# Negated maxima and reciprocals of two stacked attention layers: from TensorE broadcasts to 32x32 transposes on VectorE and small DMAs

## The chip, the core and the metric

The kernel runs on one core of a Trainium2 chip. The metric is the time of one execution on the device, in microseconds (us). The median of three runs of the kernel before is 2790.26 us.

## What is computed

The input x has 4 images of 256 channels and 64 x 64 = 4096 positions, in 32-bit floats. Two attention layers follow one another, here cut to what matters:

```python
# layer 0, for each image, xf is [256, 4096]
q = Wq @ xf + bq[:, None]; k = Wk @ xf + bk[:, None]; v = Wv @ xf + bv[:, None]
scores = einsum('bci,bcj->bij', q, k)        # 4096 x 4096
attn = softmax(scores, axis=1)               # over i
out = gamma * einsum('bcn,bnm->bcm', v, attn) + xf
# layer 1, on the result
theta = conv1x1(x, theta_w, theta_b)                   # 4096 queries
phi = maxpool2(conv1x1(x, phi_w, phi_b))               # 1024 keys
attention = softmax(einsum('nid,ndj->nij', theta, phi), axis=-1)
g = maxpool2(conv1x1(x, g_w, g_b))
out = gamma * conv1x1(einsum('ncj,nij->nci', g, attention), out_w, out_b) + x
```

## The kernel before

An image goes through phase 0 (layer 0) and phase 1 (layer 1). Each phase takes the 4096 queries in 8 chunks of 512 columns (`CH`), and each chunk walks over the keys in tiles of 128: 32 tiles in phase 0, 8 tiles in phase 1. So there are 4 x (256 + 64) = 1280 tiles. In a tile TensorE multiplies keys by queries into a score bank (`scores`, line 798, one matmul of 512 columns, three tiles ahead); ScalarE takes the exponential twice (`exps`, lines 505 and 508, the second rounded to the matmul type); GpSimd forms the rest of the rounding (`split_prob`, line 446); TensorE multiplies the values by the probabilities in three parts (`attend`, lines 821, 824 and 825, for two halves of the channels in phase 0 and one in phase 1); VectorE adds the probabilities up for the denominators (`add_prob`, line 637).

The softmax maximum of a query must be subtracted before the exponential. It is put into the score matmul as two more rows of the queries, against rows of ones in the keys. To find it, the scores are also computed the other way round, queries on the partitions: a job `ST` is a matmul of 512 columns (line 861) and a maximum over them on VectorE (`maximum`, line 675). Phase 0 needs 32 such jobs for the next chunk, phase 1 needs 8. After the last one VectorE negates and splits the maximum (lines 681, 683 and 684) into `nm_wide`. The job `M` turns it into rows: four matmuls against the identity on TensorE (line 866), and a copy of the rows into `queries` on VectorE (line 694). The next chunk's first `scores` waits for it.

The denominators: job `D1` sums over the partitions with matmuls (line 870) and VectorE takes the reciprocal (line 698). Job `D2` broadcasts the reciprocal over all partitions with matmuls against the identity (line 874, eight in the trace), and VectorE scales the chunk's output `osb` with it (line 707 in phase 0, two operations; line 716 in phase 1, one). In phase 0 GpSimd adds the input afterwards (job `N`, line 465). In phase 1 `Z` multiplies by the output weights (line 878), ScalarE scales (line 584) and GpSimd adds (job `ZA`, line 471). Between chunks the attention result is copied out of its bank: by ScalarE (`copy_o`, line 519) and, in phase 0, by VectorE for the second half (line 649); the next chunk's first `attend` waits for both.

The order of every engine is written out ahead by `make_plan`: each job is put at a tile and a place in that tile (1: before the tile's first `attend`, 2: after it, 3: at its end). TensorE follows the places; VectorE, ScalarE and GpSimd take the jobs of a tile in the same order after (or before) their own work for the tile, and a job's wait blocks all that is behind it on its engine. Banks: X0 and X1 are two spare banks of the accumulation memory, Y the second attention bank, free in phase 1. A bank is used again when its reader has freed it. While an image is in phase 1, the projections (`K0`, `V0`) and first maxima of the next image are computed as well; GpSimd forms their `XL` (line 455). SyncE only stores and loads the x chunks.

## Time and profile before

| | before |
|---|---|
| median of 3 runs | 2790.26 us (2786.15 to 2792.42) |
| profiled execution: its time | 2785.08 us |
| profiled execution: its span | 2783.3 us |
| mean granted TensorE clock | 0.984 |
| TensorE busy | 2693.6 us (97%) |
| VectorE busy | 2004.2 us (72%) |
| ScalarE busy | 1745.2 us (63%) |
| GpSimd busy | 1956.3 us (70%) |
| DMA | 85.03 MB, mean 31 GB/s |

Busy time of TensorE counts matmuls that overlap: the records last about 0.4 us each while one starts every 0.23 us. What a matmul costs is therefore read from the distance of starts. Times of one execution (2783.3 us of span, 2785.08 us in all) stand 5 us below the median of the runs.

### The profile page before, as it was taken

To read this page: it belongs to the slowest core of one execution; us is meant where nothing else is said; L and a number is where in the kernel's file an instruction comes from. 1 tells how busy PE (TensorE), PEld (TensorE's weight loads), DVE (VectorE), ACT (ScalarE), POOL (GpSimd) and SP (SyncE) were. 2 spreads that over 40 slices of the span, in tenths; PEclk is the share of its full clock that TensorE was granted. 3 is DMA by queue.
4 is the path that set the end of the run, shared out by engine and by line. 5 is a ranking of instruction groups with operands and counts; after the bars stand their busy time and mean duration, and the time that the engine had idled before them with its cause. 6 is when DMAs were issued, how large, how long until landed. Compare 5 with 4: busy or idle time off the path is not lost.

```text
span 2783.3 us, 39336 instructions
## 1 busy us (share of the span) xinstructions
PE 2693.6 (97%) x12260; PEld 2159.1 (78%) x12260; DVE 2004.2 (72%) x3303; ACT 1745.2 (63%) x3171; POOL 1956.3 (70%) x1544
## 2 busy tenths in 40 slices
PE   7999999999999999998999999999899999999988
PEld 5788888877688888887778888888767888888866
DVE  7677777767767777776776777777676777777665
ACT  5566666666756666666765566666676666666657
POOL 3677777767767767776786767777577677777768
PEclk9999999999999999999999999999999999999989
DMA  2000000012110000001211000000121000000011
GB/s 86 1 16 24 16 24 16 16 39 69 61 38 16 24 16 16 16 16 38 69 65 35 24 16 16 16 16 16 46 76 61 16 16 16 16 16 16 16 46 61
DMA packets 43194, 85.03 MB, mean 31 GB/s; under 512 B 2672, under 2 KB 2800, under 8 KB 42992
## 3 DMA queue, kind: packets, MB, share of 16 engines
q1 hardware_dynamic: 35360, 68.17, 7.2%
q10 hardware_dynamic: 7632, 14.36, 1.8%
q8 instruction: 104, 1.70, 0.3%
q14 instruction: 98, 0.80, 0.1%
HBM read 48.96 MB, written 33.55 MB: 30 GB/s over the span
## 4 chain that ended last, share of the span: by engine, by line
PE 87%; DVE 4%; issue 3%; ACT 3%; POOL 2%; DMA 0%; POOLq 0%; ACTq 0%; DVEq 0%
PE o_ps L821 18%; PE o_ps L824 18%; PE o_ps L825 18%; PE s_ps L798 10%; PE aux L861 9%; PE aux L835 2%; PE aux L874 2%; PE aux L870 2%; DVE mx L675 2%; PE aux L895 1%; POOL prob_l L446 1%; PE aux L839 1%; PE aux L878 1%; ACT queries L530 1%; PE o_ps L861 1%
## 5 line engine op out<-in xcount | busy, mean ns | idle before, releaser
L446 POOL TENSOR_TENSOR prob_l<-prob,prob_h 128x512 fp32r<-128x512 f32 x1280 | 1640.6, 1289 | 717.4 <-ACT prob_h L508 706.0
L505 ACT ACTIVATE prob<-s_ps 128x512 f32<-128x512 f32 x1280 | 767.3, 599 | 819.8 <-PE s_ps L798 817.2
L675 DVE TENSOR_REDUCE mx<-aux 128x1 f32<-128x512 f32 x1103 | 760.7, 690 | 424.0 <-PE aux L861 419.0
L821 PE MATMUL o_ps<-prob_h,vh 128*128 128x512 f32 x2304 | 926.8, 402 | 0.5 <-ACT prob_h L508 0.4
L824 PE MATMUL o_ps<-prob_l,vh 128*128 128x512 f32 x2304 | 904.6, 393 | 1.4 <-POOL prob_l L446 1.3
L825 PE MATMUL o_ps<-prob_h,vl 128*128 128x512 f32 x2304 | 903.1, 392 | 0.0
L637 DVE TENSOR_TENSOR acc<-prob,acc 128x512 f32<-128x512 f32 x1216 | 836.4, 688 | 26.8 <-ACT prob L505 11.4
L508 ACT ACTIVATE prob_h<-s_ps 128x512 fp32r<-128x512 f32 x1280 | 762.1, 595 | 0.0
L798 PE MATMUL s_ps<-queries,keys 128*128 128x512 f32 x1280 | 524.3, 411 | 17.9 <-DVE queries L694 10.8
L824 PEld LDWEIGHTS o_ps<-prob_l,vh 128*128 128x128 f32 x2304 | 436.7, 190 | 97.7 <-POOL prob_l L446 5.0
L825 PEld LDWEIGHTS o_ps<-prob_h,vl 128*128 128x128 f32 x2304 | 434.6, 189 | 99.7
L821 PEld LDWEIGHTS o_ps<-prob_h,vh 128*128 128x128 f32 x2304 | 438.5, 190 | 94.4 <-ACT prob_h L508 3.4
L861 PE MATMUL aux<-keys,queries 96*128 96x512 f32 x1103 | 442.8, 401 | 14.2 <-ACT zc L584 5.1
L798 PEld LDWEIGHTS s_ps<-queries,keys 128*128 128x128 f32 x1280 | 245.7, 192 | 86.7 <-DVE queries L694 23.5
L861 PEld LDWEIGHTS aux<-keys,queries 96*128 96x128 f32 x1103 | 208.1, 189 | 77.0 <-DVE mx L675 15.9
L675 DVE TENSOR_REDUCE mx<-o_ps 128x1 f32<-128x512 f32 x159 | 109.2, 687 | 62.9 <-PE o_ps L861 62.3
L634 DVE COPY acc<-prob 128x512 f32<-128x512 f32 x64 | 44.3, 692 | 103.8 <-ACT psums L527 101.8
L455 POOL TENSOR_TENSOR xl<-xa,xh 128x512 fp32r<-128x512 f32 x72 | 92.1, 1285 | 24.9 <-ACT xh L546 24.9
L455 POOL TENSOR_TENSOR xl<-xp,xh 128x512 fp32r<-128x512 f32 x56 | 71.6, 1286 | 54.0 <-ACT xh L546 54.0
L465 POOL TENSOR_TENSOR xa<-osb,xa 128x512 f32<-128x512 f32 x64 | 83.2, 1303 | 20.9 <-DVE osb L707 20.9
L861 PE MATMUL o_ps<-keys,queries 96*128 96x512 f32 x159 | 83.6, 526 | 5.2 <-DVE mx L675 4.0
L471 POOL TENSOR_TENSOR xa<-zc,xa 128x512 f32<-128x512 f32 x64 | 83.1, 1300 | 6.0 <-ACT zc L584 4.8
...
## 6 DMA issues: line engine op xcount, KB each, us to landing
xa<-x SPq DMA_DIRECT2D x32, 512.0 KB, 3.7
spill<-xa SPq DMA_DIRECT2D x32, 512.0 KB, 2.7
xa<-spill SPq DMA_DIRECT2D x32, 512.0 KB, 3.7
y<-xa SPq DMA_DIRECT2D x32, 512.0 KB, 2.7
xp<-x ACTq DMA_DIRECT2D x26, 512.0 KB, 3.7
xp<-x SPq DMA_DIRECT2D x2, 512.0 KB, 9.1
...
```

The costliest lines, as they stand in the source:

```text
L446: nc.gpsimd.tensor_tensor(out=prob_l[:, i, :], in0=prob[:, i, :], in1=prob_h[:, i, :].bitcast(f32), op=ALU.subtract).then_inc(pl_ready, 1)
L455: nc.gpsimd.tensor_tensor(out=xl[r % 2][:, k, :], in0=src[:, k, :], in1=xh[r % 2][:, k, :].bitcast(f32), op=ALU.subtract).then_inc(xl_read ...
L465: nc.gpsimd.tensor_tensor(out=xa[slot][:, k, :], in0=osb[:, k, :], in1=xa[slot][:, k, :], op=ALU.add).then_inc(x1_ready, 1)
L505: nc.scalar.activation(prob[:, i, :], s_ps[s][:, :], ACT.Exp).then_inc(p_ready, 1)
L508: nc.scalar.activation(prob_h[:, i, :], s_ps[s][:, :], ACT.Exp).then_inc(ph_ready, 1)
L637: nc.vector.tensor_tensor(out=acc[:, :], in0=prob[:, i, :], in1=acc[:, :], op=ALU.add).then_inc(acc_done, 1)
L675: ins = nc.vector.tensor_reduce(out=dst, in_=bank[:, :], axis=AX.X, op=ALU.max)
L798: mm(s_ps[h % SRING][:, :], keys[l][:, t * P:(t + 1) * P], queries[:, q_slot(l, b, n), :], start=True, stop=True).then_inc(s_full, 1)
L821: mm(o_ps[ct][:, :], value(vh, l, t, ct), prob_h[:, i, :], start=t == 0, stop=False)
L824: mm(o_ps[ct][:, :], value(vh, l, t, ct), prob_l[:, i, :], start=False, stop=False)
L825: last = mm(o_ps[ct][:, :], value(vl, l, t, ct), prob_h[:, i, :], start=False, stop=t == KT[l] - 1)
L861: last = mm(dst[:, :], queries[0:R3, q_slot(l, b, c), sub * P:(sub + 1) * P], keys[l][0:R3, chunk(kc)], start=True, stop=True)
```

## The change

Most `M` and `D2` jobs lose their bank and their matmuls (59 of 64 each). The negated maxima go into the columns of `nm_cols`, the reciprocals into `r_cols`. One VectorE transpose in 32x32 blocks turns each. SyncE sends the maxima straight into the queries' rows with four DMAs of 128-byte pieces, and the reciprocals with four such DMAs into a row of HBM (`r_rows`), waits for them, and reads the row back broadcast to 128 partitions into `rb`. `D2` is now VectorE work alone, at tile 5 instead of 0 of the next chunk, and reads `rb`. With it the jobs after it move by 5 tiles in phase 0; in phase 1 `Z` goes from tiles 2 and 4 to 5 and 6. Maxima are laid anew over the tiles. SyncE follows the plan's order. The score matmuls take 98 partitions instead of 128.

```diff
-                put(g, 1, on(Job("D2", *prev, 0), X1))
+                put(g + 5, 1, Job("D2", *prev, 0))
 ...
-                put(g + 28, 1, on(Job("M", 0, b, n + 1, 0), X1))
+                steps = sorted(([(0, 1, X0), (0, 1, X1)] + [(t, 3, X0) for t in range(1, 25)]
+                         + [(t, 1, X1) for t in (7, 8, 9, 23, 24, 25)]), key=lambda e: e[:2])
+                for i, (t, place, at) in enumerate(steps):
+                    put(g + t, place, maxima(0, b, n + 1, i // SUBS, i % SUBS, at))
+                put(g + 27, 1, Job("M", 0, b, n + 1, 0))
 ...
-                put(g, 1, on(Job("D2", *prev, 0), X0))
+                put(g + 5, 1, Job("D2", *prev, 0))
                 for k in range(CT):
-                    put(g + 2 + 2 * k, 3, on(Job("Z", *prev, k), X0))
-                    put(g + 3 + 2 * k, 3, Job("ZA", *prev, k))
+                    put(g + 5 + k, 3, on(Job("Z", *prev, k), X0))
+                    put(g + 6 + k, 1 + 2 * k, Job("ZA", *prev, k))
                 if n + 1 < NCH:
-                    put(g + 1, 1, on(Job("M", 1, b, n + 1, 0), Y))
+                    put(g, 1, Job("M", 1, b, n + 1, 0))
 ...
                 for s in range(SUBS):
                     put(g + s, 3, maxima(1, b, 1, 1, s, X0))
-                put(g + 4, 3, on(Job("M", 1, b, 1, 0), X0))
+                put(g + 5, 1, Job("M", 1, b, 1, 0))
 ...
+                elif name == "M" and job in ROW_OF:
+                    i = ROW_OF[job]
+                    sp.wait_ge(nm_turn, i + 1)
+                    row = queries[NM, q_slot(l, b, c), :].bitcast(f32).rearrange("h (s i r) -> h s i r", i=SUBS, r=DK)
+                    for q in range(SUBS):
+                        sp.dma_start(row[:, :, q, :], nm_turned[q * DK:q * DK + 2 * SUBS, :]).then_inc(nm_in, 16)
+                elif name == "D1" and Job("D2", l, b, c, 0) in ROW_OF:
+                    i = ROW_OF[Job("D2", l, b, c, 0)]
+                    sp.wait_ge(r_turn, i + 1)
+                    out = r_rows[row].rearrange("(s i r) -> s i r", i=SUBS, r=DK)
+                    for q in range(SUBS):
+                        sp.dma_start(out[:, q, :], r_turned[q * DK:q * DK + SUBS, :]).then_inc(r_out, 16)
+                    sp.wait_ge(r_out, 16 * SUBS * (i + 1))
+                    wait(sp, scaled, i)
+                    sp.dma_start(rb[:, :], r_rows[row:row + 1, :].broadcast_to([P, CH])).then_inc(r_in, 16)
 ...
+                    nc.vector.transpose(out=nm_turned[:, :], in_=nm_cols[:, :].bitcast(f32)).then_inc(nm_turn, 1)
 ...
+                        nc.vector.transpose(out=r_turned[:, :], in_=r_cols[:, :]).then_inc(r_turn, 1)
 ...
                             nc.vector.scalar_tensor_tensor(
                                 out=osb[:, ct, :], in0=osb[:, ct, :], scalar=cols[:, COL_G0:COL_G0 + 1],
-                                in1=bank[:, :], op0=ALU.mult, op1=ALU.mult).then_inc(
+                                in1=recip[:, :], op0=ALU.mult, op1=ALU.mult).then_inc(
```

Not shown: in phase 1 the maxima of the chunk after the next go from tiles 4 to 7 to tiles 0, 5, 6 and 7, those of the next image from tiles 2, 3, 5 and 6 to 0 to 3, and two value projections of the next image move by two to three tiles.

## Rows read from the trace of the kernel before

**Rows 1.** The page: busy time by engine, and the chain's shares by engine.
```profile
PE 2693.6 (97%) x12260; PEld 2159.1 (78%) x12260; DVE 2004.2 (72%) x3303; ACT 1745.2 (63%) x3171; POOL 1956.3 (70%) x1544
...
PE 87%; DVE 4%; issue 3%; ACT 3%; POOL 2%; DMA 0%; POOLq 0%; ACTq 0%; DVEq 0%
```
**Rows 2.** Windows table: a phase 0, two phase 1 chunks, the last phase 1.
```profile
core 0: us, PE busy (x) PEld busy (x) DVE busy (x) ACT busy (x) POOL busy (x), PEclk, DMA share, GB/s
140.00:550.00 410.00, 410.00 (x1841) 334.77 (x1840) 301.41 (x491) 253.25 (x468) 295.25 (x232) 1.00 0.06 19
...
708.65:726.06 17.41, 16.34 (x74) 11.30 (x73) 14.80 (x27) 12.85 (x23) 12.55 (x11) 1.00 0.18 62
726.06:739.44 13.38, 13.13 (x62) 9.42 (x61) 10.53 (x20) 10.94 (x21) 11.70 (x10) 1.00 0.24 79
...
2683.00:2749.00 66.00, 64.91 (x304) 48.29 (x305) 51.04 (x95) 53.85 (x101) 62.47 (x51) 1.00 0.22 73
```
**Rows 3.** Timeline, TensorE, M and a phase 0 boundary (start, length, line).
```profile
321.79 0.56 PE L866 MATMUL aux<-ident_r,nm_wide 128*128 128x128 f32 x4
322.19 0.45 PE L821 MATMUL o_ps<-prob_h,vh 128*128 128x512 f32 x1
322.47 0.40 PE L824 MATMUL o_ps<-prob_l,vh 128*128 128x512 f32 x1
...
329.45 0.39 PE L798 MATMUL s_ps<-queries,keys 128*128 128x512 f32 x1
329.68 1.05 PE L874 MATMUL aux<-ident,rsum 128*128 128x128 f32 x8
330.49 0.48 PE L821 MATMUL o_ps<-prob_h,vh 128*128 128x512 f32 x1
330.80 0.39 PE L824 MATMUL o_ps<-prob_l,vh 128*128 128x512 f32 x1
```
**Rows 4.** Timeline, VectorE, the same boundary.
```profile
328.99 0.18 DVE L698 RECIPROCAL rsum<-aux 128x4 f32<-128x4 f32 x1
329.65 0.69 DVE L649 COPY osb<-o_ps 128x512 f32<-128x512 f32 x1 [0.48 <-PE o_ps L825]
...
330.85 1.40 DVE L707 SCALAR_TENSOR_TENSOR osb<-osb,cols,aux 128x512 f32<-128x512 f32 x2
```
**Rows 5.** Timeline, TensorE, VectorE and GpSimd in regular tiles of phase 0.
```profile
757.55 0.40 PE L861 MATMUL aux<-keys,queries 96*128 96x512 f32 x1
...
759.39 0.40 PE L861 MATMUL aux<-keys,queries 96*128 96x512 f32 x1
...
757.99 0.69 DVE L675 TENSOR_REDUCE mx<-aux 128x1 f32<-128x512 f32 x1 [1.77 <-PE aux L861]
...
761.22 1.27 POOL L446 TENSOR_TENSOR prob_l<-prob,prob_h 128x512 fp32r<-128x512 f32 x1 [0.55 <-ACT prob_h L508]
...
762.27 0.69 DVE L637 TENSOR_TENSOR acc<-prob,acc 128x512 f32<-128x512 f32 x1
763.06 1.29 POOL L446 TENSOR_TENSOR prob_l<-prob,prob_h 128x512 fp32r<-128x512 f32 x1 [0.57 <-ACT prob_h L508]
```
**Rows 6.** Timeline, VectorE with both inputs in SBUF, and GpSimd beside it.
```profile
160.55 1.29 POOL L446 TENSOR_TENSOR prob_l<-prob,prob_h 128x512 fp32r<-128x512 f32 x1 [1.94 <-ACT prob_h L508]
...
162.31 0.34 DVE L654 SCALAR_TENSOR_TENSOR keys<-ppool,cols,keys 32x128 fp32r<-32x128 f32 x1
...
595.84 2.51 POOL L455 TENSOR_TENSOR xl<-xp,xh 128x512 fp32r<-128x512 f32 x2 [1.70 <-ACT xh L546]
...
597.57 0.92 DVE L654 SCALAR_TENSOR_TENSOR keys<-ppool,cols,keys 32x128 fp32r<-32x128 f32 x1
```
**Rows 7.** DMAs of the whole run, and one issue on SyncE's queue.
```profile
spill<-xa SPq DMA_DIRECT2D x32, 512.0 KB, 2.7
xa<-spill SPq DMA_DIRECT2D x32, 512.0 KB, 3.7
...
cols<-columns ACTq DMA_DIRECT2D x1, 4.5 KB, 6.5
...
338.21 0.37 SPq L415 DMA_DIRECT2D spill<-xa  x1
```
**Rows 8.** Timeline, a chunk boundary in the last phase 1.
```profile
2695.40 0.40 PE L798 MATMUL s_ps<-queries,keys 128*128 128x512 f32 x1
...
2695.56 0.18 DVE L698 RECIPROCAL rsum<-aux 128x4 f32<-128x4 f32 x1
```
**Rows 9.** Timeline, the first M within phase 1, image 0.
```profile
619.01 0.17 DVE L684 TENSOR_TENSOR nm_wide<-aux,nm_wide 128x4 fp32r<-128x4 f32 x1
...
622.69 0.50 PE L798 MATMUL s_ps<-queries,keys 128*128 128x512 f32 x1 [2.36 <-DVE queries L694]
```

More of the change, by code:

```diff
@@ L265 @@
 LAST_READ = []
+ROW_OF = {}
 for _job in job_order():
@@ L272 @@
         LAST_READ.append(Job("G1", 1, _job.b, _job.c, 0) if _job.l else Job("V0", 0, _job.b, _job.c, 1))
+    if _job.name in ("M", "D2") and _job not in BANK:
+        ROW_OF[_job] = sum(j.name == _job.name for j in ROW_OF)
     if _job.name in ("K0", "V0", "K1Q", "K1K", "T1"):
@@ L865, in entry @@
                     for s in range(SUBS):
[L866 removed]
+                        last = mm(dst[0:R3 + 2, s * P:(s + 1) * P], nm_wide[:, s, :], ident_r[:, :], start=True, stop=True)
                 elif name == "D1":
```

157 lines of the change are left out of this document (104 added, 53 removed).

## The prediction

> **What bounds the kernel now.** I read the page first. TensorE is busy 97% of the span and holds 87% of the chain that ended last, the other engines 63 to 72% [rows 1]. A share over the whole run hides two regimes, so the windows table comes next. In phase 0 (140 to 550 us) TensorE has no gap at all, and GpSimd works 295 of 410 us, VectorE 301 [rows 2]. The reader should see there that time taken from TensorE in phase 0 is time taken from the kernel, as long as nothing takes its place. In phase 1 it is closer. A chunk of images 0 to 2 takes 17.41 us while the next image's projections run, and 13.38 us later on [rows 2]. GpSimd has 8 `prob_l`, 2 `ZA` and, with the projections, about 2 `XL` a chunk, each 1.29 us: 12.9 or 15.5 us. In the last image the five records a chunk of 66 us show GpSimd busy 62.5 us [rows 2], and some records are missing: there GpSimd is the bound (10 x 1.29 = 12.9 us), and nothing taken from TensorE helps.
>
> **What a removed matmul is worth.** Records of matmuls overlap, so I take distances of starts. `M`: from 321.79 to 322.19 is 0.40 us, and the next start comes 0.28 instead of 0.23 us later, 0.45 us in all [rows 3]. `D2`: 329.68 to 330.49 is 0.81 us, then 0.31 instead of 0.23, so 0.89 us [rows 3]. 59 of each go: 59 x 1.34 = 79 us. That is the gross sum, and most of what follows is what is lost of it.
>
> **Phase 0, TensorE.** 31 `D2` and 28 `M` lie here. `D2` was not only work: it covered the copy of the output bank. VectorE's copy runs from 329.65 to 330.34 [rows 4], and the next `attend` waits for it. Without `D2` two maxima stand in that place (2 x 0.23 us, work moved, not added), so TensorE is ready at 329.68 + 0.46 = 330.14 and waits until about 330.40: 0.26 us back, a gain of about 0.6 us a boundary. 31 x 0.6 + 28 x 0.45 = 31 us. Image changes (three) had a `D2` with a wait before it and give some 2 us more: 33 us.
>
> **Phase 0, VectorE.** Per chunk the copy of the maxima rows goes (0.70 us of its own kind), and two transposes of 128 x 32 come. Not in the trace; between a 128 x 4 reciprocal (0.18 us [rows 4]) and a 128 x 512 copy (0.69 us); I take 0.23, near the small end since 32 columns are near 4. The one for reciprocals fits the 0.48 us that VectorE idles ahead of the copy [rows 4]. `D2`'s two scalings (1.40 us [rows 4]) now stand in tile 5, ahead of that tile's maximum, with no `D2` matmuls to cover them. A maximum's matmul starts at 757.55, VectorE has read it at 757.99 + 0.69 = 758.68, and the next one wants the bank at 759.39 [rows 5]: 0.71 us of slack. VectorE idles about 0.54 us a tile besides, between the end of its add (762.27 + 0.69 = 762.96) and the next maximum (757.99 + 3 x 1.84 = 763.5). So 1.4 us in tile 5 just about fits (0.54 + 0.71 = 1.25 us, 0 to 0.15 us lost). I book 0.
>
> **The new shared resource.** `D2` used to read one operand from the accumulation banks. Now both `osb` and `rb` lie in SBUF. The trace has one operation of that kind, line 654 on `ppool` and `keys`. At 162.31, with GpSimd idle since 161.84, it takes 0.34 us; at 597.57, inside a pair of GpSimd operations that ends at 598.35, it takes 0.92 us and ends at 598.49 [rows 6]. So it waits until GpSimd is done. The Trainium skill, page "SBUF — State Buffer", section "Who interferes with whom", says that a VectorE instruction with two SBUF inputs contends with a GpSimd one that reads SBUF, for a port held exclusively through a whole instruction; by that rule the trace agrees, and this change is harmed by it. In phase 0 tile 5 VectorE would start scaling at 762.27 + 0.61 = 762.88, GpSimd's next starts at 763.06 [rows 5]: VectorE comes first and GpSimd waits, which phase 0 can bear (it works 1.29 of 1.84 us a tile and TensorE needs `prob_l` more than a tile later). What decides is the second scaling, see the first rival. I take it that VectorE runs both in one go: 0.
>
> **Transfers.** One issue on SyncE costs 0.37 us; four are 1.5 us [rows 7]. A small transfer is not in the steady trace: a store of 512 KB lands after 2.7 us, a load after 3.7, and 4.5 KB at the program's start after 6.5 [rows 7]. I take up to 2.7 and 3.7, since they are of the same queue in the same stretch, and keep 6.5 as the other end. Reciprocal to `rb`: 0.18 + 0.23 + 1.5 + 2.7 + 0.37 + 3.7 = 8.7 us. Phase 0 gives from 328.99 to five tiles of 1.84 us after 329.45, about 9.7 us: hidden. In the last phase 1 the reciprocal is at 2695.56 and the chunk begins at 2695.40, with tiles of 1.61 us [rows 8]: `D2` is wanted after 8 us, so 0 to 0.7 us late. The maxima there queue on SyncE behind the reciprocals' hop and a store: free about 2700.4, issued 2702.3, landed 2704 to 2705, wanted by `scores` at tile 5, about 2703.4: about 1 us late, partly covered since TensorE has 0.5 + 1.34 us to spare per chunk under GpSimd's bound. In images 0 to 2 tiles are 2 us and it is hidden.
>
> **Phase 1.** Images 0 to 2: chunks of 17.41 us could fall to 16.07, but GpSimd's 15.5 plus one wait of about 0.65 us for VectorE's `D2` makes 16.15: 1.25 us in each of 3 chunks. Chunks of 13.4 us fall to 12.9 + 0.65 = 13.5, no gain, those around 14 give 0.3. `Z` now follows `D2` in the same tile, and TensorE waits for VectorE there, 0.4 us a chunk (0 to 1.3 + 0.7). Per image 3.8 + 1 - 2.8 = 2 us, three images 6 us gained. Last image: 7 chunks x (0.6 for the port and 0.4 for the late maxima) = 7 us lost. The first `M` within a phase 1: before, from 619.01 + 0.17 to the scores at 622.69 are 3.5 us, in which TensorE idles 2.36 [rows 9]. After: 0.23 + 1.5 + 2.0 to 2.7, and three more maxima in tiles 0 to 3 on VectorE ahead of it; I book 2 us lost per image, 8 us. In the first chunk of phase 0 in images 1 to 3 a maximum stands behind `Z` on the same bank: 1 us each, 3 us.
>
> **Sum.** 33 - 3 + 6 - 8 - 7 = 21 us gained. 2785.1 - 21 = 2764; the profiled execution stands 5 us under the median of the runs, so 2769, rounded to 2768 us.
>
> **Rivals.** First, the port changes hands between the two scalings of phase 0. GpSimd has asked since 763.06 when the first ends at 763.6; it runs 1.29 us, the second scaling ends near 765.4 instead of 764.3, that tile's maximum follows, and TensorE's next maximum finds its bank taken: 1.0 us of wait in each of 29 chunks, 29 us. 2768 + 29 = 2797, slower than before. For it: the one case in the trace shows the wait to the very end of GpSimd's work, so a GpSimd operation is not interrupted. Against: no row shows GpSimd waiting, nor who gets the port when both want it. It decides once the second scaling starts over 0.3 us late. Second, no port cost for operations of this size: GpSimd is not delayed in phase 1 and `Z` finds `osb` ready; 21 + 7 x 0.6 + 3 x (2.8 + 3 x 0.65) = 21 + 18 = 39 us gained, 2750. Against it: the 0.92 us row. Third, the transfers are late: beyond 9.7 us in phase 0 VectorE stands at `D2`, behind it the maxima and the adds, and after 0.7 us TensorE stands too. At 6.5 us a hop the chain is 15.3 us and each chunk loses 5 us; at 4.5 us a hop about 1.6 us in phase 0 and 2 to 3 us in phase 1, 28 x 0.9 + 28 x 1.5 = 67 us, 2835. Half that lateness, only in phase 1, gives 2810, which I take for it. Fourth, the moved maxima do not fill the boundary and the gain of phase 0 is eaten by small waits: 2788.
>
> **How the numbers follow.** Forecast 2768: 0.40. Changing port 2797: 0.25. No port cost 2750: 0.15. Late transfers 2810 and above: 0.13. Fourth 2788: 0.07. A measurement of this kernel tells about 0.2% (5.6 us) from no change. Faster: 0.40 + 0.15 and a little of the first and fourth, 0.58. Same: 0.14. Slower: 0.28. The range goes from 2742 (second rival, with `Z` never waiting) to 2806 (first rival and some late transfers).
>
> **What would show it.** The line 874 and 866 groups shrink to 40 and 20 matmuls. In phase 0 a boundary should show a gap of about 0.26 us ahead of line 821, released by a copy. In tile 5 the two scalings should last about 0.74 us each, back to back, with GpSimd late; if the second lasts near 1.8 us and line 861 waits for line 675, it is the first rival. VectorE waiting for a DMA at `D2` is the third. In the last image chunks should be 13.5 us; 12.9 means that the port costs nothing. The prediction is wrong as a whole if phase 0 chunks do not get about 1 us shorter.

## The result and the profile after

The changed kernel takes 2889.89 us (median, 2882.71 to 2892.73) where the kernel before takes 2789.36 us beside it: 1.0356 times as long (95% interval 1.0343 to 1.037), 100 us slower. The profiled execution has a span of 2885.6 us and a mean granted clock of 0.971 (before: 2783.3 us, 0.984). This is the page of after, to be laid beside [rows 1]:

```profile
PE 2681.1 (93%) x11552; PEld 2098.0 (73%) x11552; DVE 2017.8 (70%) x3362; ACT 1743.6 (60%) x3171; POOL 1984.0 (69%) x1546
PE 78%; DVE 10%; issue 5%; ACT 3%; DMA 2%; SPq 1%; POOL 1%; ACTq 0%; POOLq 0%; DVEq 0%
```

TensorE's records are 708 matmuls fewer, but only 12.5 us of busy time (2693.6 to 2681.1), and its share of the chain fell from 87% to 78%. VectorE's rose from 4% to 10%, and DMA and SyncE's queue, with nothing before, now hold 3%. So waits took the place of work. Windows like those of [rows 2]: one of phase 0 in after, then the whole phase 1 of image 0 in the kernel before and in after:

```profile
140.00:550.00 410.00, 403.13 (x1749) 322.77 (x1748) 302.67 (x492) 249.69 (x461) 298.74 (x230) 1.00 0.07 21
```
```profile
605.31:748.24 142.93, 131.30 (x598) 97.17 (x598) 111.66 (x196) 101.81 (x183) 105.20 (x84) 0.95 0.18 60
```
```profile
608.40:771.25 162.85, 127.40 (x506) 90.82 (x506) 112.77 (x203) 101.33 (x182) 105.26 (x84) 0.91 0.19 61
```

Phase 0, where TensorE had no gap, now has 6.9 us of gaps in 410 us. In this phase 1 TensorE was idle for 12 of 143 us and is now idle for 35 of 163 us, and its granted clock fell from 0.95 to 0.91. The distances between the phases' first score matmuls, added up over the four images, say how much each phase lost (the last phase 1 is taken to the end of the program; a regular chunk is the mean of the second to the seventh chunk of each image):

| | before | after |
|---|---|---|
| phase 0, sum | 2164.1 us | 2185.3 us |
| phase 1, sum | 548.2 us | 629.6 us |
| a regular chunk of phase 0 | 64.29 us | 64.81 us |
| phase 1 by image | 142.9, 143.7, 143.3, 118.2 us | 162.8, 166.8, 164.5, 135.4 us |

So 21 us are lost in phase 0, where 33 - 3 were to be gained, and 81 us in phase 1, where 9 were to be lost.

**The boundary of phase 0**, after (compare [rows 3] and [rows 4]; start, length, engine, line):

```profile
329.21 0.18 DVE L767 RECIPROCAL r_cols<-aux 128x4 f32<-128x4 f32 x1
329.43 0.21 DVE L770 STREAM_TRANSPOSE r_turned<-r_cols 128x32 f32<-128x32 f32 x1
329.67 1.28 SPq L465 DMA_DIRECT2D r_rows<-r_turned  x4
330.02 0.69 DVE L706 COPY osb<-o_ps 128x512 f32<-128x512 f32 x1 [0.38 <-PE o_ps L906]
330.05 0.62 PE L942 MATMUL aux<-keys,queries 96*128 96x512 f32 x2
330.81 0.47 PE L902 MATMUL o_ps<-prob_h,vh 128*128 128x512 f32 x1
331.85 0.35 SPq L468 DMA_DIRECT2D rb<-r_rows  x1
```

`D2`'s matmuls are gone and two maxima stand in their place. The second starts 0.23 us after the first, so TensorE could go on at 330.05 + 2 x 0.23 = 330.51; the next `attend` starts at 330.81, once VectorE has copied the bank (330.71). The wait is 0.30 us. The reciprocals' chain runs as meant: the read back is issued 2.6 us after the reciprocal starts and lands 3.4 us later, at about 335.3, six us ahead of its use.

**Tile 5 of phase 0**, after (compare [rows 5]):

```profile
341.13 2.44 DVE L784 SCALAR_TENSOR_TENSOR osb<-osb,cols,rb 128x512 f32<-128x512 f32 x2
341.33 1.69 POOL L503 TENSOR_TENSOR prob_l<-prob,prob_h 128x512 fp32r<-128x512 f32 x1 [0.59 <-ACT prob_h L565]
343.50 0.68 DVE L732 TENSOR_REDUCE mx<-aux 128x1 f32<-128x512 f32 x1
344.23 0.50 PE L942 MATMUL aux<-keys,queries 96*128 96x512 f32 x1 [0.85 <-DVE mx L732]
```

The two scalings take 2.44 us together, not 1.40. GpSimd's operation, which starts 0.20 us after the first scaling, takes 1.69 instead of 1.29 us: it waits for that scaling. It ends at 343.02, and the second scaling, which needs 0.74 us, ends at 343.57: it ran from about 342.83, once GpSimd was nearly done. The maximum comes behind, and TensorE waits 0.85 us for its bank. The groups of lines 784 and 793:

```profile
L784 DVE SCALAR_TENSOR_TENSOR osb<-osb,cols,rb 128x512 f32<-128x512 f32 x56 | 68.4, 1262 | 0.0
L784 DVE SCALAR_TENSOR_TENSOR osb<-osb,cols,aux 128x512 f32<-128x512 f32 x8 | 5.6, 744 | 0.8 <-PE aux L955 0.8
L793 DVE TENSOR_TENSOR osb<-osb,rb 128x512 f32<-128x512 f32 x31 | 34.9, 1125 | 0.3 <-DMA rb<-r_rows 0.3
```

The same scaling takes 744 ns where its second input is a bank and 1262 ns on average where it is `rb`. The 56 come in pairs, and it is the second of each that pays (1.7 of 2.44 us). Line 793, in phase 1, had 683 ns before.

**Whom TensorE waits for**, after (total us, times, longest):

```profile
PE aux L959 <- DVE osb L793: 36.6, 22, 2.7
PE aux L942 <- DVE mx L732: 33.7, 40, 1.3
PE s_ps L879 <- DMA queries<-nm_turned: 28.5, 11, 4.3
PE o_ps L942 <- DVE nm_cols L746: 26.7, 19, 2.0
```

The second row is mostly tile 5 of phase 0 (23.9 us in 28 waits). The other three lie in phase 1 as it is measured here: `Z` behind `D2`, the first maximum of a chunk behind the negation that still reads its bank Y, and scores whose rows are not there. Of the 28.5 us for rows, 16.5 are the first `M` of each image (four waits of 4.1 to 4.3 us), 6.7 the first chunk of the next image (three), and only 5.3 all other chunks (four waits, all in the last image). In the kernel before, `Z` waits for VectorE 0.9 us in the whole run:

```profile
PE aux L878 <- DVE osb L716: 0.9, 1, 0.9
```

One place shows all three, a boundary of the last phase 1, after:

```profile
2791.58 2.59 SPq L459 DMA_DIRECT2D queries<-nm_turned  x4
...
2794.58 1.30 DVE L793 TENSOR_TENSOR osb<-osb,rb 128x512 f32<-128x512 f32 x1
2795.20 0.50 PE L879 MATMUL s_ps<-queries,keys 98*128 98x512 f32 x1 [1.33 <-DMA queries<-nm_turned]
2796.25 1.02 PE L959 MATMUL aux<-osb,wo 128*128 128x512 f32 x2
...
2802.04 1.28 SPq L465 DMA_DIRECT2D r_rows<-r_turned  x4
2803.02 0.16 DVE L746 TENSOR_TENSOR nm_cols<-o_ps,nm_cols 128x4 fp32r<-128x4 f32 x1
2803.24 0.50 PE L942 MATMUL o_ps<-keys,queries 96*128 96x512 f32 x1 [1.29 <-DVE nm_cols L746]
2805.07 2.77 SPq L459 DMA_DIRECT2D queries<-nm_turned  x4
```

The maxima's columns are turned at 2803.22 + 0.21 = 2803.43, but SyncE is waiting at that time for the reciprocals' first hop; it sends the read back first and issues the maxima's four DMAs from 2805.07, and they alone take 2.77 us of its queue. Each takes 611 ns at the median (292 ns for a reciprocals' write, 350 ns for the read).

**The clock.** TensorE's clock falls after stretches in which it idled, though not after each of them. Two pairs of windows of 3 us, around that boundary (columns as in [rows 2]):

```profile
2771.00:2774.00 3.00, 1.85 (x13) 1.33 (x12) 2.72 (x10) 1.83 (x4) 1.72 (x2) 0.96 0.00 1
2774.00:2777.00 3.00, 3.00 (x9) 2.35 (x8) 2.01 (x4) 1.09 (x2) 0.83 (x1) 0.50 0.26 88
...
2786.00:2789.00 3.00, 1.70 (x12) 1.25 (x11) 2.72 (x9) 2.51 (x5) 3.00 (x4) 1.00 0.01 3
2789.00:2792.00 3.00, 3.00 (x13) 2.48 (x14) 2.61 (x5) 1.59 (x4) 1.69 (x3) 1.00 0.21 71
```

In the first pair TensorE idles 1.15 us, and the window behind it is at 0.50 (1.2 GHz, half of 2.4): it holds nine matmuls. In the second pair it idles 1.30 us and the clock stays at 1.00, with thirteen matmuls in the window behind. What decides between the two these windows don't show. The price of the lower clock can be read: the third matmul of `attend` starts 427 ns after the second (median of 31) instead of 232.5 ns. Stretches at 1.2 GHz add up to 89 us before and 172 us after, and 56 and 142 us of these lie in phase 1. So what a wait costs here is not always over when it ends.

### The profile page after: what moved, and what is told of

Same layout as the page of the kernel before. It is cut to its first block, busy times and chain, and to the rows that moved or that the text cites. A ratio compares the mean times of both kernels' runs of the same rounds, so it can differ in the third digit from the quotient of the medians.

```text
span 2885.6 us, 38574 instructions
## 1 busy us (share of the span) xinstructions
PE 2681.1 (93%) x11552; PEld 2098.0 (73%) x11552; DVE 2017.8 (70%) x3362; ACT 1743.6 (60%) x3171; POOL 1984.0 (69%) x1546
## 4 chain that ended last, share of the span: by engine, by line
PE 78%; DVE 10%; issue 5%; ACT 3%; DMA 2%; SPq 1%; POOL 1%; ACTq 0%; POOLq 0%; DVEq 0%
PE o_ps L902 17%; PE o_ps L905 16%; PE o_ps L906 16%; PE aux L942 9%; PE s_ps L879 9%; PE aux L959 2%; DVE osb L784 2%; PE aux L916 2%; DVE acc L694 2%; DVE mx L732 2%; PE aux L976 1%; PE aux L951 1%; PE aux L920 1%; PE o_ps L942 1%; ACT queries L587 1%
## 5 line engine op out<-in xcount | busy, mean ns | idle before, releaser
L503 POOL TENSOR_TENSOR prob_l<-prob,prob_h 128x512 fp32r<-128x512 f32 x1280 | 1657.4, 1302 | 746.1 <-ACT prob_h L565 719.0
L732 DVE TENSOR_REDUCE mx<-aux 128x1 f32<-128x512 f32 x1097 | 752.6, 688 | 407.9 <-PE aux L942 406.6
L905 PE MATMUL o_ps<-prob_l,vh 128*128 128x512 f32 x2304 | 917.9, 398 | 1.0 <-POOL prob_l L503 0.9
L879 PE MATMUL s_ps<-queries,keys 98*128 98x512 f32 x1280 | 526.7, 413 | 39.5 <-DMA queries<-nm_turned 28.5
L902 PEld LDWEIGHTS o_ps<-prob_h,vh 128*128 128x128 f32 x2304 | 441.4, 192 | 116.7 <-ACT osb L576 16.5
L879 PEld LDWEIGHTS s_ps<-queries,keys 98*128 98x128 f32 x1280 | 247.9, 194 | 114.8 <-DMA queries<-nm_turned 40.2
L942 PE MATMUL o_ps<-keys,queries 96*128 96x512 f32 x165 | 100.3, 608 | 36.1 <-DVE nm_cols L746 26.7
L959 PE MATMUL aux<-osb,wo 128*128 128x512 f32 x128 | 82.2, 731 | 40.7 <-DVE osb L793 36.6
L512 POOL TENSOR_TENSOR xl<-xp,xh 128x512 fp32r<-128x512 f32 x56 | 71.3, 1280 | 59.9 <-ACT xh L603 59.9
```

The source lines that it names most:

```text
L503: nc.gpsimd.tensor_tensor(out=prob_l[:, i, :], in0=prob[:, i, :], in1=prob_h[:, i, :].bitcast(f32), op=ALU.subtract).then_inc(pl_ready, 1)
L512: nc.gpsimd.tensor_tensor(out=xl[r % 2][:, k, :], in0=src[:, k, :], in1=xh[r % 2][:, k, :].bitcast(f32), op=ALU.subtract).then_inc(xl_read ...
L732: ins = nc.vector.tensor_reduce(out=dst, in_=bank[:, :], axis=AX.X, op=ALU.max)
L879: mm(s_ps[h % SRING][:, :], keys[l][0:R3 + 2, t * P:(t + 1) * P], queries[0:R3 + 2, q_slot(l, b, n), :], start=True, stop=True).then_inc(s ...
L902: mm(o_ps[ct][:, :], value(vh, l, t, ct), prob_h[:, i, :], start=t == 0, stop=False)
L905: mm(o_ps[ct][:, :], value(vh, l, t, ct), prob_l[:, i, :], start=False, stop=False)
```

## The experiments

Theory: phase 0 loses by the port that changes hands (first rival) and by score matmuls of 98 partitions; phase 1 loses because `D2` and `Z` stand in one tile and the rows and maxima are squeezed around them. Rivals: late transfers are the cause, or moving `M` off TensorE is itself a loss. All results, with phases measured as above. Medians are of four runs each (of the kernel before four to seven), and a ratio is to the kernel before as it ran beside that kernel (medians 2786.6 to 2790.7 us); the phases are those of the profiled execution.

| run | median us | ratio (95%) | phase 0 | phase 1 |
|---|---|---|---|---|
| before | 2789.4 | 1 | 2164.1 | 548.2 |
| after | 2889.9 | 1.0356 (1.0343 to 1.037) | 2185.3 | 629.6 |
| rows98 | 2803.5 | 1.0055 (1.0038 to 1.0072) | 2179.2 | 551.6 |
| r128 | 2869.6 | 1.0283 (1.0265 to 1.03) | 2170.3 | 627.5 |
| m_pe | 2908.5 | 1.0428 (1.0409 to 1.0448) | 2197.6 | 630.7 |
| d2_pe | 2877.4 | 1.0319 (1.0302 to 1.0335) | 2213.4 | 587.1 |
| rb_psum | 2925.3 | 1.0487 (1.0461 to 1.0514) | 2187.9 | 667.1 |
| split | 2885.2 | 1.0341 (1.0326 to 1.0357) | 2177.9 | 634.6 |
| split2 | 2854.2 | 1.0245 (1.0222 to 1.0268) | 2149.0 | 629.8 |
| y4 | 2864.6 | 1.0261 (1.0245 to 1.0276) | 2188.4 | 602.2 |
| y4z67 | 2859.3 | 1.0253 (1.0237 to 1.0268) | 2191.1 | 596.5 |
| m_first | 2903.9 | 1.0411 (1.0383 to 1.0438) | 2184.4 | 649.4 |
| p1_before | 2804.8 | 1.0049 (1.0034 to 1.0064) | 2180.1 | 546.6 |
| layout | 2856.2 | 1.0237 (1.0222 to 1.0252) | 2177.5 | 605.2 |
| oldmax | 2932.9 | 1.0511 (1.0493 to 1.0528) | 2189.3 | 670.4 |
| best2 | 2755.1 | 0.9877 (0.9863 to 0.9892) | 2131.9 | 548.5 |

### 98 partitions instead of 128

**rows98** is the kernel before with that edit alone (`nm_wide`, the rows of ones and `M`'s output are cut to match):

```diff
-                mm(s_ps[h % SRING][:, :], keys[l][:, t * P:(t + 1) * P], queries[:, q_slot(l, b, n), :],
+                mm(s_ps[h % SRING][:, :], keys[l][0:R3 + 2, t * P:(t + 1) * P], queries[0:R3 + 2, q_slot(l, b, n), :],
```

> The kernel before, with the score matmuls over 98 partitions instead of 128 and nothing else of the change. In the changed kernel the distance of starts between attend's second and third matmul is 232.5 ns instead of 228.7 ns, some 0.3 us in a chunk of phase 0. Theory: the 98 partitions do it, and this kernel is 10 to 15 us slower than before (about 2802 us). Rival: the distance comes from something else, and the time is that of before within 3 us.

By its ratio some 15 us slower; phase 0 alone is 15 us longer. Two successive starts of `D1`, one chunk apart, in the kernel before and then in rows98:

```profile
327.86 0.95 PE L870 MATMUL aux<-ones,psums 128*128 128x1 f32 x8
...
392.19 0.95 PE L870 MATMUL aux<-ones,psums 128*128 128x1 f32 x8
```
```profile
330.66 0.95 PE L870 MATMUL aux<-ones,psums 128*128 128x1 f32 x8
...
395.50 0.95 PE L870 MATMUL aux<-ones,psums 128*128 128x1 f32 x8
```

392.19 - 327.86 = 64.33 before, 395.50 - 330.66 = 64.84 us here. In the regular chunks of phase 0 the mean distance between the second and third matmul of `attend` grows from 228.6 to 232.6 ns, from the first to the second from 232.1 to 234.0. The score matmul with fewer rows takes no less time, and its neighbours take more.

**r128** undoes the same edit in the changed kernel, with the unused rows of the queries set to zero once:

```diff
-                mm(s_ps[h % SRING][:, :], keys[l][0:R3 + 2, t * P:(t + 1) * P], queries[0:R3 + 2, q_slot(l, b, n), :],
+                mm(s_ps[h % SRING][:, :], keys[l][:, t * P:(t + 1) * P], queries[:, q_slot(l, b, n), :],
```

> The changed kernel with the score matmuls over 128 partitions again (the spare rows of the queries are zeroed once at the start). Theory (98 partitions lengthen every tile's matmuls a little, as in the kernel before with 98 rows, which was 16 us slower): phase 0 chunks go from 64.8 to 64.3 us and the time to about 2874 us. Rival (in the changed kernel other waits hide that): 2886 us or more.

20 us come back, 15 in phase 0; the regular chunk falls from 64.81 to 64.38 us, and the distance from the second to the third matmul of `attend` to 229.0 ns. Both directions agree: this edit costs 15 to 20 us, about three times the 5.6 us that can be told from no change.

### M and D2, one at a time

**m_pe** is after, with `M` back on TensorE at its old tiles:

```diff
-                put(g + 27, 1, Job("M", 0, b, n + 1, 0))
+                put(g + 28, 1, on(Job("M", 0, b, n + 1, 0), X1))
 ...
-                    put(g, 1, Job("M", 1, b, n + 1, 0))
+                    put(g + 1, 1, on(Job("M", 1, b, n + 1, 0), Y))
```

> The changed kernel with the maxima's rows (M) back on TensorE and their copy back on VectorE; reciprocals by DMA, maxima at the new tiles. Theory (most of the loss is the port and Z behind D2, the late rows of maxima are the smaller part): TensorE does 59 x 0.45 = 27 us more and loses the 29 us of waits for the rows by DMA, so about 2888 us, 2875 at best with fewer drops of the clock. Rival (the rows' DMAs, 2.6 us for four issues, are the main cause, through what queues behind them): 2850 us or less.

Slower by 19 us than after, where about 2888 us, no change, was expected. The profiled execution is the fastest of the four, 14 us above after's: 12 in phase 0 (a regular chunk of 65.13 instead of 64.81 us, so 0.3 us for each `M`) and 1 in phase 1. Moving `M` is thus a gain in phase 0. In phase 1 it is no gain that this run shows (its four times lie 10 us apart): rows by DMA cost about as much as they save. The rival (2850 us or less, `M`'s move as the main loss) falls.

**d2_pe** is after, with `D2` back on TensorE at tile 0, and `N`, `Z` and `ZA` at their old tiles:

```diff
-                put(g + 5, 1, Job("D2", *prev, 0))
+                put(g, 1, on(Job("D2", *prev, 0), X1))
 ...
-                put(g + 5, 1, Job("D2", *prev, 0))
+                put(g, 1, on(Job("D2", *prev, 0), X0))
                 for k in range(CT):
-                    put(g + 5 + k, 3, on(Job("Z", *prev, k), X0))
+                    put(g + 2 + 2 * k, 3, on(Job("Z", *prev, k), X0))
```

> The changed kernel with the reciprocals' broadcast (D2) back on TensorE, at tile 0 of the next chunk, and N, Z and ZA at their old tiles; maxima's rows by DMA. Theory (port and Z behind D2): 59 x 0.89 = 52 us of TensorE come back, 8 us of copy wait, 33 us of port waits in phase 0 and about 40 us of waits of Z in phase 1 go: about 2860 us, and in phase 0 a chunk is 0.45 us shorter than before. Rival (late rows are the main cause in phase 1): 2900 us or more.

Phase 1 gets 42.5 us shorter. Phase 0 gets 28 us longer, but not for `D2` alone: in this layout a maximum follows `D2` on the same bank X1 and waits for the scaling, 28 times.

```profile
PE aux L942 <- DVE osb L784: 37.4, 28, 1.3
PE s_ps L879 <- DMA queries<-nm_turned: 16.5, 4, 4.3
```

So this run doesn't price `D2` in phase 0, and its time lies between the theory (2860) and the rival (2900). It does show in phase 1 that the late `D2`, with the `Z` and `ZA` that follow it, costs 42 us there, and that without it only four waits for rows are left, one per image at the first `M`, of about 4.1 us.

### The port

**rb_psum** is after; ScalarE copies `rb` into a bank, and `D2` reads the bank:

```diff
+                if name == "D2" and job not in PE_D2:
+                    wait(act, free[BANK[job]], USE[job])
+                    act.wait_ge(r_in, 16 * (ROW_OF[job] + 1))
+                    nc.scalar.activation(bank[:, :], rb[:, :], ACT.Copy).then_inc(full[BANK[job]], 1)
```

> The changed kernel, but ScalarE copies the broadcast reciprocals from SBUF into an accumulation bank (X1 in phase 0, X0 in phase 1) and D2 reads that bank, so no VectorE operation of D2 has two SBUF inputs. Adds 59 copies of 0.6 us to ScalarE. Theory (VectorE and GpSimd exclude each other when both read SBUF): the two scalings of D2 take 1.4 us instead of 2.44, the wait of the next maximum (1.0 us per chunk) is gone, phase 0 chunks are 63.9 us instead of 64.8, and the time is 2840 to 2855 us. Rival (the wait comes from D2's place in tile 5 alone): phase 0 chunks stay at 64.5 us or more and the time at 2880 us or more.

```profile
L791 DVE SCALAR_TENSOR_TENSOR osb<-osb,cols,aux 128x512 f32<-128x512 f32 x64 | 45.0, 744 | 16.4 <-ACT aux L598 15.6 <-PE aux L962 0.8
L800 DVE TENSOR_TENSOR osb<-osb,aux 128x512 f32<-128x512 f32 x32 | 22.0, 686 | 50.4 <-ACT aux L598 49.1 <-PE aux L962 1.3
```

The means of 1262 and 1125 ns become 744 and 686: the long scalings come from the second input in SBUF, and from nothing else in these instructions. The time gets worse (2925 us, where 2840 to 2855 was expected), since the copy stands behind ScalarE's exponentials and VectorE waits 49.1 us for it in phase 1. The cause is shown; the cure is no cure.

**split** is after, with the second scaling as a job of its own a tile later:

```diff
+                    put(g + 6, 1, Job("D3", *prev, 0))
 ...
-                        for ct in range(CT):
+                        for ct in range(CT) if job in BANK else range(1):
```

> The changed kernel with D2 of phase 0 in two jobs, the first scaling at tile 5 and the second at tile 6, so that GpSimd's work between them no longer stands in one tile of VectorE. Theory (the port changes hands between the two, and 1.0 us a chunk is lost by it): the wait of the maximum's matmul for its bank in phase 0 (23.9 us in all) goes, phase 0 chunks are 63.9 us instead of 64.8, and the time is about 2864 us. Rival (any operation with two SBUF inputs there costs the same): phase 0 chunks of 64.6 us or more.

Only 5 us (a regular chunk of 64.68 us), where 26 were expected. GpSimd's `N` for the first half was now ahead of the second scaling:

```profile
342.48 1.28 POOL L523 TENSOR_TENSOR xa<-osb,xa 128x512 f32<-128x512 f32 x1
342.49 1.83 DVE L798 SCALAR_TENSOR_TENSOR osb<-osb,cols,rb 128x512 f32<-128x512 f32 x1
```

GpSimd is 0.01 us ahead, and the scaling takes 1.83 us: it ends 0.56 us after GpSimd, so it ran its 0.74 us from 343.58, 0.18 us ahead of GpSimd's end, as in after. **split2** has the same edit, and `N` and what follows it one tile later:

```diff
-                    c, h = prev[2], g + 5
+                    put(g + 6, 1, Job("D3", *prev, 0))
+                    c, h = prev[2], g + 6
```

> The changed kernel with D2's two scalings in phase 0 at tiles 5 and 6, and N, X and what follows one tile later, so that no N of GpSimd stands beside the second scaling. Theory (in the run with the second scaling at tile 6 it still took 1.83 us because N had started 0.01 us ahead of it): both scalings take 0.74 us, the wait of the maximum's matmul in phase 0 is gone (it was 23.9 us, then 12.0 us), phase 0 chunks are 63.8 us, the time about 2862 us. Rival: 64.5 us and 2880 us.

```profile
L785 DVE SCALAR_TENSOR_TENSOR osb<-osb,cols,rb 128x512 f32<-128x512 f32 x28 | 20.9, 745 | 0.0
L798 DVE SCALAR_TENSOR_TENSOR osb<-osb,cols,rb 128x512 f32<-128x512 f32 x28 | 20.8, 744 | 0.0
```

Both are 0.745 us, with both inputs still in SBUF. The regular chunk falls from 64.81 to 63.64 us, phase 0 by 36 us. Now it is GpSimd alone that waits, behind each scaling:

```profile
337.70 0.75 DVE L785 SCALAR_TENSOR_TENSOR osb<-osb,cols,rb 128x512 f32<-128x512 f32 x1
337.90 1.70 POOL L504 TENSOR_TENSOR prob_l<-prob,prob_h 128x512 fp32r<-128x512 f32 x1 [0.59 <-ACT prob_h L566]
```

Of its 1280 `prob_l`, 74 take over 1.4 us here, 47 in after and none in the kernel before. Phase 0 can bear that, since a `prob_l` takes 1.29 us of a tile of 1.84 us. So two scalings in a row lose the port in between, and one at a time VectorE loses nothing. The Trainium skill, page "SBUF — State Buffer", section "Who interferes with whom", has such VectorE instructions share with GpSimd a port that is held for a whole instruction. By these rows the trace agrees, in both directions: GpSimd's 1.70 us and VectorE's 1.83 us are each a wait for the other, up to its last 0.2 us.

### Phase 1

**p1_before** is after with phase 1 planned as before (`D2` and `M` on TensorE in it, maxima at their old tiles), and the first chunk of phase 0 of images 1 to 3 too:

```diff
-                put(g + 5, 1, Job("D2", *prev, 0))
+                put(g, 1, on(Job("D2", *prev, 0), X0))
 ...
-                for s, (t, place) in enumerate(((0, 1), (5, 3), (6, 3), (7, 3))):
-                    put(g + t, place, maxima(1, b, n + 2, 1, s, Y))
+                for s in range(SUBS):
+                    put(g + 4 + s, 3, maxima(1, b, n + 2, 1, s, Y))
```

> The changed kernel with phase 1, and the first chunk of phase 0 of images 1 to 3, planned as before (M and D2 on TensorE, old tiles); phase 0 otherwise as changed. Phase 1 of the changed kernel takes 630 us in all against 548 us before. Theory: phase 1 goes back to 143 us in images 0 to 2 and 118 us in image 3, and the whole to 2805 to 2812 us, what is left over the kernel before being the 98 rows. Rival: part of phase 1's loss comes from phase 0's transfers or from the 98 rows, and it stays over 2825 us.

Phase 1 is back at 546.6 us. All of its loss is in the plan of phase 1 itself (with the first chunk behind it), none spills over from the rest of phase 0. What of that plan, five more runs ask.

**y4**: after, with one maximum per chunk moved from tile 0 to tile 4:

```diff
-                for s, (t, place) in enumerate(((0, 1), (5, 3), (6, 3), (7, 3))):
+                for s, (t, place) in enumerate(((4, 3), (5, 3), (6, 3), (7, 3))):
```

> The changed kernel with one maximum of each phase 1 chunk (bank Y) at tile 4, place 3, instead of tile 0, place 1. Theory: at tile 0 it stands right behind the negation on the same bank, and TensorE waits 26.7 us in all for that (line 746); the wait goes, and 20 to 27 us with it: about 2865 us. Rival (phase 1 waits for the late rows of maxima and for Z anyway, and that wait is only moved): 2882 us or more.

Phase 1 gains 27 us. That this is as much as the 26.7 us of waits behind `nm_cols`, which are gone, is in part chance. `Z`'s wait falls from 36.6 to 19.3 us too, though nothing moved it, and other waits grow: the maxima at tiles 4 to 7 now wait for one another's bank for 21.6 us (in after that row is 3.2 us), and the rows' wait is 31.4 us.

```profile
PE o_ps L942 <- DVE mx L732: 21.6, 19, 2.4
PE aux L959 <- DVE osb L793: 19.3, 15, 2.1
```

**y4z67** adds `Z` at tiles 6 and 7 instead of 5 and 6:

```diff
-                    put(g + 5 + k, 3, on(Job("Z", *prev, k), X0))
+                    put(g + 6 + k, 3, on(Job("Z", *prev, k), X0))
```

> The changed kernel with phase 1's maximum on Y at tile 4, place 3, and Z at tiles 6 and 7 instead of 5 and 6, one tile behind D2. Theory: TensorE's wait for D2 ahead of Z (36.6 us, with the maximum moved 19.3 us) goes, and some 15 to 20 us with it: about 2847 us. Rival (Z later holds up ScalarE and GpSimd at the chunk's end, or the late rows take over the wait): 2860 us or more.

`Z`'s wait for `D2` falls to 6.5 us, but phase 1 only by another 6 us; 48 us stay above the kernel before, and the rival's number came (2859). At its new place `Z` waits for something else, the reciprocal of `D1`, which reads the same bank X0:

```profile
PE aux L960 <- DVE r_cols L768: 11.2, 27, 0.5
```

`attend` also waits 9.3 us for ScalarE's copy of its bank between chunks (`copy_o`), for which it doesn't wait in after.

**m_first**: after; in phase 1 SyncE sends the maxima ahead of the reciprocals' wait and read:

```diff
-                    sp.dma_start(rb[:, :], r_rows[row:row + 1, :].broadcast_to([P, CH])).then_inc(r_in, 16)
+                    held.append((i, row))
+                    if not (l == 1 and c + 2 < NCH):
+                        fetch()
```

> The changed kernel, but in phase 1 SyncE sends the maxima's rows before it waits for the reciprocals' row and reads it back. The rows then land about 1.5 us sooner and the reciprocals about 2 us later. Theory (the single queue has too much in one boundary: 1.2 + 2.5 us of issues and two hops): the wait of the scores for the rows (21.8 us) shrinks to under 8 us, VectorE waits for the reciprocals instead and Z with it, and the time is 2880 to 2900 us. Rival (the rows alone are late): 2870 us or less.

```profile
PE aux L969 <- DVE osb L803: 48.6, 26, 2.7
PE s_ps L889 <- DMA queries<-nm_turned: 24.4, 8, 4.3
```

Slower by 14 us: the wait for rows falls from 28.5 to 24.4 us, and `Z`'s grows from 36.6 to 48.6, since `rb` now comes late (VectorE waits 8.2 us for it, 0.3 in after). The rows' wait did not fall under 8 us, as was expected, because the edit changes nothing for the first `M` of an image and for the first chunk of the next: they keep their 23.3 us. In the other chunks it falls from 5.3 to 1.1 us. In this order of the queue one transfer is earlier only at the other's cost. That late rows are the main cause falls with it: they are the smaller part.

**layout**: p1_before, with only the new tiles of the maxima in phase 1 and none of its transfers:

```diff
-                for s in range(SUBS):
-                    put(g + 4 + s, 3, maxima(1, b, n + 2, 1, s, Y))
+                for s, (t, place) in enumerate(((0, 1), (5, 3), (6, 3), (7, 3))):
+                    put(g + t, place, maxima(1, b, n + 2, 1, s, Y))
 ...
-                    for s, (t, place, at) in enumerate(((2, 3, Y), (3, 3, Y), (5, 3, X0), (6, 3, X0))):
+                    for s, (t, place, at) in enumerate(((0, 1 if n else 3, X0), (1, 3, X0), (2, 3, Y), (3, 3, Y))):
```

> The kernel with phase 1 as before (M and D2 on TensorE at the old tiles), with one thing of the change in phase 1: the new layout of the maxima over the tiles. No transfer of maxima or reciprocals in phase 1. Theory 1 (the layout is the main cause): phase 1 takes 590 us or more in all instead of 547 us, and the whole 2850 us or more. Theory 2 (the transfers and the late D2 are): phase 1 takes 575 us or less, that is the 27 us of the one maximum behind the negation, and the whole 2830 us or less.

Phase 1 is 59 us longer than p1_before's, without any transfer in it. Theory 1 is met, 605 and 2856 us. The phase 1 of image 0, and a wait of TensorE:

```profile
608.37:764.33 155.96, 135.75 (x598) 101.49 (x598) 112.11 (x195) 101.05 (x182) 103.96 (x83) 0.91 0.16 55
```
```profile
PE aux L949 <- DVE osb L800: 12.6, 18, 1.2
```

The wait is a collision that after doesn't have (a maximum on X0 behind `D2` on X0), so not all of the 59 us are after's. And it is far too small for 59 us. TensorE idles 71.7 us in all four phases 1, only 26 more than in p1_before (46.1). What is left is the clock, 0.91 in this window as in after: TensorE works 119 us of phase 1 at 1.2 GHz instead of 48.

**oldmax** is the reverse: transfers in phase 1, `Z` at 6 and 7, maxima at their old tiles:

```diff
-                    put(g + 5 + k, 3, on(Job("Z", *prev, k), X0))
+                    put(g + 6 + k, 3, on(Job("Z", *prev, k), X0))
 ...
-                for s, (t, place) in enumerate(((0, 1), (5, 3), (6, 3), (7, 3))):
-                    put(g + t, place, maxima(1, b, n + 2, 1, s, Y))
+                for s in range(SUBS):
+                    put(g + 4 + s, 3, maxima(1, b, n + 2, 1, s, Y))
 ...
-                    for s, (t, place, at) in enumerate(((0, 1 if n else 3, X0), (1, 3, X0), (2, 3, Y), (3, 3, Y))):
+                    for s, (t, place, at) in enumerate(((2, 3, Y), (3, 3, Y), (5, 3, X0), (6, 3, X0))):
```

> The changed kernel with the maxima of phase 1 at the tiles where they were before (the chunk after the next on Y at tiles 4 to 7, the next image at tiles 2, 3, 5 and 6), and Z at tiles 6 and 7; maxima's rows and reciprocals still by DMA. Theory 1 (layout): phase 1 takes 570 us or less and the whole 2830 us or less. Theory 2 (transfers, late D2 and Z): phase 1 takes 590 us or more, like the run with two of these moved (596 us), and the whole 2850 us or more.

The slowest of all, 2932.9 us, phase 1 at 670.4:

```profile
PE aux L943 <- ACT zc L642: 22.4, 23, 2.6
```

The row is the next image's maxima behind `Z` on X0, which is a reason to move them. Here theory 2 is met, which spoke against the layout as the cause. So the parts are not additive: the new tiles of the maxima cost up to 59 us with the old jobs, and the transfers with the old tiles (and `Z` at 6 and 7) cost 124 us (670.4 - 546.6); together they cost 83.

What does add up is TensorE's own time. For each run, taken against p1_before: the idle time that was added, plus what its work at 1.2 GHz costs more, less the matmuls that are gone. At 1.2 GHz a share of (427 - 230) / 427 = 0.46 of the time is lost (427 ns as above; 230 lies between the 228.6 ns of the kernel before and the 232.5 of after), and the matmuls that are gone from phase 1 are priced as in the prediction, 28 x 0.89 + 31 x 0.45 = 39 us. The right column is an estimate by this sum; in layout no matmul is gone.

| run | TensorE idle in phase 1 | its work at 1.2 GHz | phase 1 longer, measured | estimate |
|---|---|---|---|---|
| p1_before | 46.1 us | 48.0 us | | |
| layout | 71.7 us | 119.3 us | 58.6 us | 25.6 + 32.9 = 58.5 us |
| y4z67 | 102.4 us | 107.4 us | 49.9 us | 56.3 + 27.4 - 39 = 45 us |
| y4 | 108.9 us | 120.1 us | 55.6 us | 62.8 + 33.3 - 39 = 57 us |
| after | 131.2 us | 128.7 us | 83.0 us | 85.1 + 37.2 - 39 = 83 us |
| m_first | 138.8 us | 157.0 us | 102.8 us | 92.7 + 50.3 - 39 = 104 us |
| oldmax | 118.0 us | 244.2 us | 123.9 us | 71.9 + 90.5 - 39 = 123 us |

So of after's loss in phase 1 about 37 us are the lower clock. In oldmax the clock costs more than the added waits themselves, and in layout too.

### Putting it together

**best2** is p1_before with 128 partitions and the scalings of split2:

```diff
+                    put(g + 6, 1, Job("D3", *prev, 0))
-                    c, h = prev[2], g + 5
+                    c, h = prev[2], g + 6
 ...
+            nc.vector.memset(queries[R3:P, :, :].bitcast(f32), 0.0)
 ...
+                mm(s_ps[h % SRING][:, :], keys[l][:, t * P:(t + 1) * P], queries[:, q_slot(l, b, n), :],
```

> Phase 1 (and the first chunk of phase 0 of images 1 to 3) planned as before, scores over 128 partitions, and in phase 0 D2's two scalings at tiles 5 and 6, with GpSimd's N from tile 7 on. Theory: the change's gain in phase 0 is real once the 98 rows and the port waits are gone. Removed TensorE work per chunk 0.6 + 0.45 us, so phase 0 chunks of 63.2 to 63.4 us instead of 64.3, 27 to 30 us in all: about 2762 us, faster than before. Rival (GpSimd and VectorE still exclude each other often enough): 2780 us or more.

2755.07 us, 0.9877 (0.9863 to 0.9892) of the kernel before: 33 us gained, all in phase 0 (2131.9 us). A regular chunk takes 63.15 us instead of 64.29; `D1` from chunk to chunk, 388.09 - 324.92 = 63.17 us, against 64.33:

```profile
324.92 0.95 PE L964 MATMUL aux<-ones,psums 128*128 128x1 f32 x8
...
388.09 0.95 PE L964 MATMUL aux<-ones,psums 128*128 128x1 f32 x8
```

It is the fastest of the kernels here. It is what the change was worth in phase 0, once the port's turns and the 98 partitions were out; in phase 1 the change is left out altogether, so 39 of 64 `M` and 36 of 64 `D2` are on TensorE, five of each in after.

## Why the prediction was wrong

Forecast 2768 us, range 2742 to 2806; measured 2890. The forecast had phase 0 30 us shorter and phase 1 9 us longer. Phase 0 got 21 us longer, so 51 us are missing there, and phase 1 got 81 us longer, so 72 us are missing there. The mechanism of the gain was right, and three steps failed. The two scalings of `D2` were booked at 0 ("VectorE runs both in one go"); that cost 1.17 us a regular chunk, 33 us. The 98 partitions had no term: 14 us in the regular chunks. And the sum of phase 1 booked waits of 0.4 us a chunk for `Z`, nothing for the bank of a moved maximum, and nothing for the lower clock: TensorE idles 85 us more there, and the clock costs about 36 us more than before. The 0.25 given to the first rival met the mechanism of phase 0, but not the time: 2797 is 93 us short. Step by step:

**What a removed matmul is worth: right.** 0.6 us a boundary after 0.26 us of copy wait, and 0.45 us an `M`. The copy wait is 0.30 us, `M` is worth 0.3 us a regular chunk (m_pe), and best2's chunk is 1.14 us shorter where 1.05 was the sum (64.29 to 63.15). Its phase 0 gains 32 us; 33 were forecast.

**`D2` in tile 5, "I book 0": wrong.** The working went by 1.40 us for two scalings and 1.25 us of slack. With 2.44 us TensorE waits 0.85 us. The step that failed is "I take it that VectorE runs both in one go". Its alternative, the first rival, put the second scaling's end 1.0 us late and the price at 29 us; 28 waits with 23.9 us stand in the trace, and split2 gives back 36 us. The rows even held the reason: GpSimd asks 0.2 us after VectorE starts, so it always asks before the first scaling ends, and [rows 6] shows that an operation already at the port is not interrupted. The rival's own deciding point, over 0.3 us, was met: the second scaling starts about 1.0 us late (342.83 instead of 341.87). Its sum was 0.2 us off: 763.6 + 1.29 + 0.70 is 765.6, not 765.4. The last test that the prediction names for itself, chunks of phase 0 about 1 us shorter, failed with +0.52 us.

**98 partitions: not costed at all.** It stood in the change's description, and no term of the sum answers to it. I had taken fewer rows for free. They cost 15 us (rows98) to 20 us (r128).

The regular chunk can be followed from run to run: 64.29 us before, 63.15 in best2 (-1.14, `D2` and `M` gone), 63.64 in split2 (+0.49, 98 partitions), 64.81 in after (+1.17, both scalings in one go). In all that is +0.52, 15 us over 28 chunks. The rest of phase 0's 21 us stands in the first chunks of images 1 to 3 (70.0, 70.1 and 68.8 us before, 71.2, 72.4 and 72.4 after): 7 us lost, where 2 us of gain and 3 us of loss were booked.

**Reciprocals' transfers: right, and over-estimated.** The chain was to take 8.7 us and takes 6.1 (329.21 to about 335.3), hidden in phase 0. The transposes were 0.23 and are 0.21 us. VectorE waits for `rb` 0.3 us in the whole run. Third rival: wrong as to `rb`.

**SyncE's issues: mis-sized.** 0.37 us each was read from a large store; a maxima DMA takes 0.61, so four are 2.6 and not 1.5 us. Their landing is quicker than booked: in the boundary above issue starts at 2791.58 and ends at 2794.17, and the scores start at 2795.20, 1.0 us later. In total 3.6 us against 1.5 + 2.0 to 2.7 forecast: the two errors cancel. The first `M` of an image (4.1 us of wait, [rows 9] 2.4) is 1.7 us worse; I booked 2. Not booked were the rows for the first chunk of the next image, 6.7 us in three waits.

**`Z` behind `D2`, "0.4 us a chunk": wrong.** 36.6 us in 22 waits is 1.7 us each. The term had 0 to 1.3 + 0.7 as its ends, and 1.7 lies near the upper one; the middle that was booked was wrong. `D2` took 1125 ns, not 683: the port again, this time in front of TensorE. But these 0.44 us are a quarter of the wait. The rest no run prices by itself; that `Z` stands in the tile of `D2`, so that all that is ahead of `D2` on VectorE delays it, is argued from the order of the jobs and from y4, where one moved maximum halves the wait. Taking `D2`, `Z` and `ZA` back was worth 42 us of phase 1.

**The moved maxima of phase 1: seen as work, not as a bank.** I counted three more maxima ahead of `M` on VectorE. What I did not ask is what frees Y at tile 0: the negation, which comes last in the previous chunk. y4 prices that maximum at 27 us, with all that it sets off.

**The sum of phase 1: wrong in kind.** I added up small terms (+6, -8, -7) as if TensorE's 1.3 us a chunk were spendable. All the waits fell on TensorE, and no term stood for the clock. With the sum of the table above, against the kernel before (45.9 us idle, 50.4 us of work at 1.2 GHz): 85.3 us more idle, 0.46 x 78.3 = 36 us for the clock, 39 us of work gone, so 82 us; measured 81. That is an estimate, and it is the step where the prediction has nothing at all.

**What stays open.** The three waits of phase 1 (36.6 + 28.5 + 26.7 = 91.8 us) are near the 85 us of added idle time, but y4, y4z67 and m_first show that they are not independent. When a wait brings the clock down and when it doesn't was not found. Nor was a single plan of 8 tiles that holds both transfers without loss, if there is one. And it is not known why a 98-row matmul lengthens its neighbours.
